# Turning the head of TensorE's expert loop in a two-layer graph network, with six products ahead of it

**Profiler page.** The page is one execution under the profiler, slowest core; times in us unless marked ns, Lnnn a source line. Parts: engine busy times, 40 slices in busy tenths (PEclk is TensorE's granted clock), DMA queues, the critical chain, the costliest instruction groups (busy, mean ns, idle before and its releaser), DMA issues. The chain is left out here.

```text
span 5143.6 us, 87297 instructions
## 1 busy us (share of the span) xinstructions
PE 3604.9 (70%) x14952; PEld 2261.5 (44%) x14955; DVE 3373.5 (66%) x9271; ACT 1715.4 (33%) x5344; POOL 2911.4 (57%) x2437
## 2 busy tenths in 40 slices
PE   0687677676899999653683897767766774329993
PEld 0344222222677777543472564434333332216662
DVE  4666567666899999664345565877777777315555
ACT  1344344344233233211001462666666662101110
POOL 1666588688788888503331236777777770442220
PEclk9899888788899999875556997786888776569996
DMA  8567677677676767753223213444444442322115
GB/s 289 101 122 128 110 117 114 98 117 103 102 106 104 103 102 105 157 145 118 87 92 124 73 33 93 117 118 117 117 120 118 118 117 83 143 96 63 63 61 170
DMA packets 419074, 574.26 MB, mean 112 GB/s; under 512 B 63941, under 2 KB 354076, under 8 KB 416533
## 3 DMA queue, kind: packets, MB, share of 16 engines
q0 software_dynamic: 185920, 285.92, 31.5%
q1 hardware_dynamic: 224350, 254.40, 16.4%
q10 hardware_dynamic: 8716, 33.03, 1.6%
HBM read 317.74 MB, written 256.22 MB: 112 GB/s over the span
## 5 line engine op out<-in xcount | busy, mean ns | idle before, releaser
L355 POOL DMA_INDIRECT agg<-rows,idx x880 | 1521.7, 1729 | 436.9 <-ACT rows L333 203.9
L2696 POOL DMA_INDIRECT ring<-projected,ix x832 | 816.1, 981 | 253.8 <-issue 232.7
L2986 PE MATMUL pa<-weighted,one_hot 128*128 128x264 f32 x1760 | 732.2, 537 | 289.4 <-DVE weighted L2828 274.1
L368 PE MATMUL pr<-XN,mt 128*128 x1760 | 659.3, 463 | 21.5 <-issue 0.5
L2986 PEld LDWEIGHTS pa<-weighted,one_hot 128*128 128x128 f32 x1760 | 364.9, 244 | 558.5 <-issue 262.2
L1848 POOL DMA_INDIRECT expert_out<-yo,row_i x190 | 184.5, 971 | 550.8 <-DVE row_i L1897 493.4
L339 ACT ACTIVATE mt<-pm 128x128 f32<-128x128 f32 x880 | 241.9, 275 | 757.5 <-PE pm L377 747.9
L333 ACT ACTIVATE rows<-pr 128x260 f32<-128x260 f32 x880 | 341.1, 388 | 296.9 <-PE pr L368 272.0
L2837 DVE TENSOR_TENSOR XN<-pa,XN 128x264 f32 x880 | 376.5, 428 | 64.2 <-PE pa L2986 35.3
L2828 DVE TENSOR_TENSOR weighted<-ring,step_weight 128x264 f32<-128x264 f32 x880 | 365.3, 420 | 79.2 <-issue 76.0
L1111 PE MATMUL py<-z,WS 128*128 128x256 f32 x1700 | 399.7, 379 | 0.8 <-DVE z L1016 0.8
(11 more groups left out here) (390 smaller groups left out, 6168.9 us busy)
## 6 DMA issues: line engine op xcount, KB each, us to landing
src_rows<-srows SPq DMA_DIRECT2D x110, 512.0 KB
agg<-WS ACTq DMA_DIRECT2D x16, 1625.0 KB, 27.4
agg_in<-agg SPq DMA_DIRECT2D x40, 650.0 KB, 7.0
xi<-expert_in SPq DMA_DIRECT2D x190, 128.5 KB, 2.1
expert_in<-zeros SPq DMA_DIRECT2D x47, 514.0 KB, 16.1
y_in<-expert_out SPq DMA_DIRECT2D x30, 640.0 KB, 5.9
agg<-rows,idx POOLq DMA_INDIRECT x880
ring<-projected,ix POOLq DMA_INDIRECT x832
```

The costliest lines, as they stand in the source:

```text
L355: pool.indirect_dma_start(out=self.g.agg[a][:, :], out_offset=bass.IndirectOffsetOnAxis(ap=self.IDX[:, h, j:j + 1], axis=0), in_=self.R[:, ...
L368: pe.matmul(self.pr[:, j % 2, 0:GW], self.MT[:, j % 4, :], cut(self.g.XN, at * GW, [1, GW]), start=True, stop=True).then_inc(self.s_r, 1)
L2696: pool.indirect_dma_start(out=cut(RG, (b * U + j) * XW, [1, XW]), out_offset=None, in_=flat(g.xp, 0, [XW, NP], [1, XW]), in_offset=bass.In ...
L2986: pe.matmul(pa[:, j % 4, 0:AW], OH[:, j % 4, :], PR[:, j % 4, :], start=True, stop=True).then_inc(s_pa, 1)
```

**Starting point.**

| what | value |
|---|---|
| median of 3 runs | 5144.15 us (5142.29 to 5148.36) |
| the profiled execution | 5145.46 us |
| its span in the trace | 5143.6 us |
| PE, VectorE, ScalarE, GpSimd busy | 70%, 66%, 33%, 57% |
| first layer's experts, first to last bias addition after `hidden` | 2482.2 to 2709.0 us |
| second layer's experts, the same | 4600.1 to 5046.4 us |
| TensorE's granted clock, whole span | 0.81 of 2.4 GHz |

**Computes.**

```python
def _L0_ffn_ref(x, router_w, router_b, W1, b1, W2, b2):      # E = 32, H = 64
    idx = jnp.argmax(xf @ router_w.T + router_b, axis=-1)
    h = jax.nn.relu(jnp.einsum('nd,ndh->nh', xf, W1[idx]) + b1[idx])
    out = jax.nn.relu(jnp.einsum('nh,nhd->nd', h, W2[idx]) + b2[idx])

def _L1_ffn_ref(x, gate_w, gate_b, W1, b1, W2, b2):          # E = 8, H = 512, two choices
    def step(acc, params):
        w1, bb1, w2, bb2, we = params
        h = jax.nn.gelu(xf @ w1 + bb1, approximate=False)
        return (acc + we[:, None] * (h @ w2 + bb2), None)
...
x = x + _L0_gnn_ref(xn, ...) + _L0_mix_ref(xn, ...)
x = x + _L0_ffn_ref(_layernorm(x), ...)
x = x + _L1_gnn_ref(xn, ...) + _L1_mix_ref(xn, ...)
x = x + _L1_ffn_ref(_layernorm(x), ...)
```

**Patch.** On PE alone, the loop of the experts is cut at another place: its body now begins with `outputs` and ends with `inputs`, so that the read of the experts' numbers, which stands at the head of the body, comes after `inputs` and ahead of `outputs`; it reads six numbers where it read four. The order of the products stays as it was. In the first layer, six products of 512 columns (the identity times the first weights, into a PSUM buffer that `hidden` overwrites) are issued ahead of everything else, once the expert weights have landed.

```diff
-                inputs(0)
                 pe.wait_ge(g.s_ffw, NWT)
                 pe.wait_ge(s_one, 1)
+                if not layer:
+                    for _ in range(6):
+                        pe.matmul(ph[:, 0, :], g.ident[:, :], cut(W1, 0, [1, 512]), start=True, stop=True)
+                inputs(0)
                 hidden(0, of_steps(0, 2))
                 inputs(1)
                 turned(0)
-                with pe.Fori(1, TURNS - 1) as i:
-                    ex = of_steps(i * 2 - 2, 4)
-                    hidden(i, ex[2:4])
-                    inputs(i + 1)
+                hidden(1, of_steps(2, 2))
+                inputs(2)
+                with pe.Fori(1, TURNS - 2) as i:
+                    ex = of_steps(i * 2 - 2, 6)
                     outputs(i - 1, ex[0:2])
                     turned(i)
-                ex = of_steps(TURNS * 2 - 4, 4)
-                hidden(TURNS - 1, ex[2:4])
-                outputs(TURNS - 2, ex[0:2])
+                    hidden(i + 1, ex[4:6])
+                    inputs(i + 2)
+                ex = of_steps(TURNS * 2 - 6, 6)
+                outputs(TURNS - 3, ex[0:2])
+                turned(TURNS - 2)
+                hidden(TURNS - 1, ex[4:6])
+                outputs(TURNS - 2, ex[2:4])
                 turned(TURNS - 1)
-                outputs(TURNS - 1, ex[2:4])
+                outputs(TURNS - 1, ex[4:6])
```

**Predicted.** PE's idle read at the first layer's loop head and its low clock were taken as the bound: 29 - 8 = 21 us gained kept low, 41 x 1.4 - 7 = 50 kept high, about 40 expected; 5105 us, range 5075 to 5136.

**Outcome.** Run time went up by 0.65%.

The change made the kernel slower: 5179.44 us median (5174.74 to 5183.19, 4 runs) against 5146.25 us for the kernel before in the same measurements, a ratio of 1.0065 (95% interval 1.0053 to 1.0078), or 33 us. 5105 us had been predicted, with 5136 us as the upper end.

A forecast was written before the change was run, and what follows sets the result against it.

The forecast's parts named there:

- the bound of the first layer's experts: First layer's experts, loop's head: PE idle 0.7 us a turn over 41 turns, waiting for the expert numbers.
- twelve queued products: First layer's loop head: twelve products queued over the 2.15 us read, instead of two transposes, remove most of about 29 us.
- way to no gain: First layer: clock falls back, six-number read opens its gap ahead of results, 8 us of added products stay: 5152 us.
- the six products raise the clock: Ahead of first layer's loop: clock raised, then swinging; about 40 us gained, between 50 kept high and 21 kept low.
- The turn of 4.3 us: First layer's loop at 2.4 GHz: VectorE bounds the turn, 2.8 us busy plus part of its read; 1.4 us saved, 41 times.
- The six products' cost: Head of the first layer's experts: twelve records cost about 8 us, 7 us of them on the path.
- The second layer: Second layer's experts: PE busy 160.82 of 162 us at full clock, no gap to close; at most 3 us either way.

**Why the prediction was wrong.**

**Main cause.** A turn of the loop is two blocks of 128 rows, and PE reads the numbers of their experts at the head of its loop's body. The new body needs the numbers of turns two apart and reads six in one go where four were read before, two of them for nothing. A read of PE grew from about 1.8 to about 2.9 us a turn. Made six numbers long at its old place, the read cost the first layer's experts 41.4 us (226.8 to 268.2 us), a microsecond a turn for a read that was a microsecond longer; the new order gave back 8 of them (260.1 us without the six products); the measured stage was 261.0 us, 34.2 us over the kernel before. With four numbers laid side by side and read in one load, and nothing else undone, 25.2 of the 34.2 us were gone (235.8 us), and the kernel took 5148.27 us, a ratio of 1.0005 (0.9994 to 1.0016) to the one before.

**The bound, rightly read.** The prediction put the bound of the first layer's experts at the loop's head, where PE waited bare for the numbers, 0.7 us a turn. That was so: making only the read longer, at that place, made the stage longer by as much, 41.4 us for a read that was 1.0 us a turn longer.

**The step that failed: that twelve queued products would cover the read.** The prediction took 2.15 us, seen in the first turn, where the load of four numbers took 0.34 us, as the time to be covered, set twelve queued products against it, and booked 29 us. The gap did not close but moved ahead of the result products and grew to 1.6 us a turn. The cover is not the time of the products but what is left of them when PE's queue, the sequence in which PE takes up its instructions, reaches the read. In the change, PE's queue in one turn and in the next (the last waits ahead of the inputs' transposes at L1952, then the loop's head at L2001 and the read at L1944):

```profile
L1952 PEldq FUSED_REGOPS  x1: 46/46/46, 2606.6 to 2606.6; - x1
L1952 PEldq ALU_OP  x1: 32/32/32, 2606.7 to 2606.7; - x1
L2001 PEldq ALU_OP  x1: 32/32/32, 2606.8 to 2606.8; - x1
L1944 PEldq TENSOR_LOAD <-expert_of_step x1: 817/817/817, 2607.3 to 2607.3; - x1
```

```profile
L1952 PEldq FUSED_REGOPS  x1: 46/46/46, 2612.4 to 2612.4; - x1
L1952 PEldq ALU_OP  x1: 32/32/32, 2613.3 to 2613.3; - x1
L2001 PEldq ALU_OP  x1: 32/32/32, 2613.4 to 2613.4; - x1
L1944 PEldq TENSOR_LOAD <-expert_of_step x1: 1722/1722/1722, 2613.9 to 2613.9; - x1
```

The result products began at 2604.55, 2610.23 and 2617.8 us. From them to the loop's head PE's queue took 2.3 and 3.2 us, and the head with the read 3.4 and 4.4 us: 5.7 and 7.6 us a turn, while the products of a turn last 4.95 us from the first to the last (2604.55 to 2609.50). About 0.9 us of the second turn is the wait for the inputs' load between the two lines of L1952; without it the queue still needs 5.7 and 6.7 us. When the queue came to the loop's head in the first of these turns, 2.7 us of products were left (2606.8 to 2609.50) against 3.4 us of head and read, and PE stood idle for the difference, 0.7 us. A read can be hidden behind products only while PE's queue needs less time for a turn than its products do; here it needed more.

**The longer read, named and mispriced.** The prediction's way to no gain had the clock fall back and the read of six open its gap ahead of the results, and gave it 8 us, those of the added products. Both conditions came true, but the price was wrong, as the lengths of the two reads were not compared: two more register operations at 0.28 us, and a load of 0.82 or 1.7 us in place of 0.33 or 1.0 us, are 1.1 us a turn, 45 us over 41 turns, against 29 us booked as gain. The two unused numbers were in the diff.

**The clock.** The prediction let the six products raise the clock and expected it to swing. It rose in them (without them it was 0.50 there too), stayed high for about 7 us while PE was busy for 5.72 of 8 us, and was 0.50 from then to the end of the stage, as it had been throughout before. Without the products the stage took 260.1 us instead of 261.0. No run held the clock high through this stage. The turn of 4.3 us that the prediction gave the higher clock is under the 5.7 and 6.7 us that PE's queue needed here without its wait, and the register operations in it do not follow the clock: a register operation of the read took 146 to 151 ns in this stage at 0.50 and in the second layer's at 1.00. The Trainium skill, Advanced Engine Details and Errata, Clock Domains, says the same: the PE sequencer runs at 1.2 GHz while the array runs at up to 2.4 GHz. The trace agrees, by those 146 to 151 ns.

**The six products' cost.** 7 us on the path were predicted; from VectorE's first instruction of the stage to the first bias addition it was 5.3 us more. The direction held.

**The second layer.** The prediction gave this loop at most 3 us either way, as PE had no gap there. It gained 4.5 us, and with four numbers side by side 10 us. But the loop was far nearer to its edge than "nothing to close" says: with six numbers at the old place it lost 48 us. Dense there meant just covered.

**What stays open.** With a read shorter than that of the kernel before, the new order still took 9 us more in the first layer's experts. The old order with four numbers laid side by side was not run. There the stage followed the read's length, so a load of 0.33 us in place of a mean of 0.67 would, as an estimate, have brought its 226.8 us to about 213 us, and against that the new place would cost some 23 us; with six numbers the new place gained 8 us, and with two loads of two it lost 3.5. The trace of the new order with four side by side shows PE waiting for the inputs' DMA ahead of the read. Freeing those buffers earlier by moving VectorE's copies to the head of its loop took that wait away and made another one, so what this wait alone costs was not separated. The 4.3 us between the two stages lie in code that the change doesn't touch; no row here explains them, nor the second layer's gain of 4.5 us.

**What to carry to other kernels.**

Moving a read behind queued products hides it only if the queue of that engine (waits, register operations, branches, loads) needs less time for a turn than the products; add up both for a turn before counting on it. Rotating a loop changes which values it needs at its head: count what is read, since a value read for nothing costs as much as one that is used, and lay the values of a turn side by side so that one load gets them. A stage without gaps may be at the edge of one; look for how much cover stands behind each read or wait, not for idle time alone.

**What the runs showed of the hardware that was not expected.**

The load of numbers into PE's registers depends on how many there are and on where they begin, by a factor of three. In the first layer's experts four numbers took 0.33 us in one turn and 1.0 us in the next as the offset moved on by two numbers; laid in a row of their own, always at a multiple of four numbers, they took 0.33 us (328 to 335 ns, 27 loads). Two took 0.54 us in most turns, six 0.82 or 1.5 to 1.8 us. VectorE's load of four went the same way, 0.35 and 0.98 us.

The clock did not rise in the first layer's experts although PE's records cover 52.43 of 60 us before the change, and it fell there within about 8 us of having risen.
